# Gated cross attention with a mixture of experts: the edge tiles' softmax work in two parts by stacks

**Profiler page.** One profiled execution on the slowest core, in us unless ns is written; L12 is line 12 of the kernel. 1 busy time (PEld: TensorE's weight loads), 2 busy tenths in 40 slices (PEclk: granted clock), 3 DMA queues, 4 the chain that ended last, 5 costly groups with the idle time before them and its releaser, 6 DMA issues. The chain is left out here.

```text
span 659.0 us, 10489 instructions
## 1 busy us (share of the span) xinstructions
PE 582.8 (88%) x3232; PEld 457.9 (69%) x3232; DVE 420.6 (64%) x872; ACT 290.7 (44%) x549; POOL 197.3 (30%) x187
## 2 busy tenths in 40 slices
PE   3637888889869896988969999999999999999997
PEld 3526655556546664654658888888888888888886
DVE  5497658764887659655755757657475674756454
ACT  3444596446844494637604234242243423334222
POOL 4183035300560036100022432323233242342333
PEclk9777998899999899979979999999999999999999
DMA  5882425333442526272221220212203122031220
GB/s 172 182 223 75 109 59 146 71 98 85 109 106 72 126 50 158 45 244 55 50 101 33 71 81 11 97 64 81 80 0 106 54 81 80 1 112 48 88 75 32
DMA packets 43585, 58.13 MB, mean 88 GB/s; under 512 B 8448, under 2 KB 25856, under 8 KB 43520
## 3 DMA queue, kind: packets, MB, share of 16 engines
q1 hardware_dynamic: 42592, 56.16, 31.1%
q10 hardware_dynamic: 960, 1.57, 1.0%
HBM read 33.13 MB, written 6.11 MB: 60 GB/s over the span
## 5 line engine op out<-in xcount | busy, mean ns | idle before, releaser
L1257 POOL TENSOR_TENSOR hl<-sg,hh 128x512 fp32r<-128x512 f32 x72 | 93.6, 1301 | 219.2 <-ACT hh L1302 219.2
L581 ACT ACTIVATE ex<-sT 128x512 f32<-128x512 f32 (+1 forms) x160 | 92.5, 593 | 95.6 <-PE sT L998 74.3
L1296 ACT ACTIVATE sg<-pg 128x512 f32<-128x512 f32 x72 | 43.1, 598 | 181.6 <-PE pu L1590 181.5
L1605 PE MATMUL py<-split,hh 128*128 128x256 f32 x576 | 113.9, 282 | 0.0
L683 DVE TENSOR_REDUCE mx<-smax 128x2 f32<-128x308 f32 x187 | 81.5, 473 | 32.6 <-PE smax L953 31.5
L1605 PEld LDWEIGHTS py<-split,hh 128*128 128x128 f32 x576 | 93.4, 189 | 3.4 <-POOL hl L1257 0.3
L1590 PE MATMUL pu<-x2h,split 128*128 128x512 f32 x288 | 90.6, 396 | 0.0
L1590 PE MATMUL pg<-x2h,split 128*128 128x512 f32 x288 | 90.3, 395 | 0.0
L1605 PE MATMUL py<-split,hl 128*128 128x256 f32 x288 | 80.7, 282 | 0.0
L1590 PEld LDWEIGHTS pu<-x2h,split 128*128 128x128 f32 x288 | 54.1, 188 | 13.1
L1435 DVE TENSOR_TENSOR sg<-cwb,sg 128x512 f32<-128x512 f32 x64 | 56.9, 890 | 9.4 <-DMA cwb<-cwt_d 6.8
(11 more groups left out here) (163 smaller groups left out, 962.7 us busy)
## 6 DMA issues: line engine op xcount, KB each, us to landing
cwb<-cwt_d SPq DMA_DIRECT2D x64, 256.0 KB, 3.4
qs<-qh SPq DMA_DIRECT2D x56, 128.0 KB, 2.5
ks<-km SPq DMA_DIRECT2D x16, 231.0 KB, 3.4
qs<-ql SPq DMA_DIRECT2D x28, 128.0 KB, 2.6
at<-rden_d SPq DMA_DIRECT2D x56, 64.0 KB, 2.3
out<-x SPq DMA_DIRECT2D x7, 512.0 KB, 4.4
wx<-in_wx SPq DMA_DIRECT2D x9, 384.0 KB, 7.0
x<-in_x SPq DMA_DIRECT2D x3, 1024.0 KB, 13.5
```

The lines of the kernel that those rows point to most:

```text
L581: nc.scalar.activation(ex[:, g % 2, i % 5, q0:HALF], ST[i % 2][:, q0:HALF], ACT.Exp).then_inc(exp_s, 1)
L1257: nc.gpsimd.tensor_tensor(hl[:, i % R, :], sg[:, i % R, :], hh[:, i % R, :], ALU.subtract).then_inc(hl_done, 1)
L1296: nc.scalar.activation(sg[:, i % R, :], PG[i % RG][:], ACT.Silu).then_inc(sg_s, 1)
L1605: return nc.tensor.matmul(PY[j // 2][:, (j % 2) * D:(j % 2 + 1) * D], ha[:, i % R, j * P:(j + 1) * P], wa[:, e, 2 * C * I:XW], start=first ...
```

**Starting point.**

| | before |
|---|---|
| median of 3 runs | 659.81 us |
| profiled execution | 660.77 us, span 659.0 us |
| PE busy | 582.8 us (88%) |
| DVE busy | 420.6 us (64%) |
| ACT busy | 290.7 us (44%) |
| POOL busy | 197.3 us (30%) |
| granted clock of TensorE, 40 to 55 us | 0.52 |
| the same, 62 to 100 us | 1.00 |
| TensorE busy, 62 to 100 us | 34.19 of 38.00 us |
| TensorE busy, 240 to 262 us | 17.29 of 22.00 us |

**Reference program.**

```python
x = x + tanh(g_xattn) * attention(ctx, ctx, layernorm(x))
x = x + tanh(g_ffn) * ffn(layernorm(x))
# attention
scores = q @ k.T + rel          # rel = bias[q, clip(q - k, -4, 4) + 4], bias = q @ p_params
scores = where(q >= k, scores, -1e30)
out = softmax(scores) @ v       # then @ Wo.T
# ffn: router picks 4 of 8 experts, plus a shared one
y = sum_e cw[e] * (silu(x @ Wg[e]) * (x @ Wu[e])) @ Wd[e] + shared(x)
```

**Change tried.**

- The work on both edge tiles is cut by stacks in two halves. The first half (stacks 0 to 3, the first 8 heads) is done where it was done before; the second half's maximum of tile 1 and its subtractions come after the next unit's first rows: VectorE takes the maximum at step 5 of h = 0, GpSimd subtracts behind it, and TensorE waits for that at steps 10 and 14.
- GpSimd builds both tables in a row and subtracts no maximum between them; tile 0's table is written in two halves. At the start tile 1 is worked on ahead of tile 0, and the scores come in that order.
- The residual of a batch's first half moves from step 19 of h = 1 to step 0 of the next h = 0, behind the statistics of the next x.
- The denominators' round trip through DRAM comes ahead of the new keys' in SyncE's queue; the reciprocals move from step 9 to step 7, and in the last batch's h = 0 the divisions stand at steps 13 and 14, not at step 19.

```diff
@@ -194,7 +195,11 @@
...
-        return (p // (2 * NG)) + 2 * (p % 2)
+        return 1 - p // (2 * NG) + 2 * (p % 2)
+    def half_stacks(part):
+        return slice(part * NSTK // 2, (part + 1) * NSTK // 2)
@@ -329,8 +334,6 @@
...
                 sp.dma_start(kept[32 * j + HD:32 * j + 32, 0:2, :], kept[32 * j:32 * j + HD, 2:4, :]).then_inc(shift_in, 16)
-            if new_keys is not None:
-                keys_out(new_keys)
             sp.wait_ge(rden_s, u + 1)
@@ -340,6 +343,7 @@
...
             if new_keys is not None:
+                keys_out(new_keys)
                 keys_in(new_keys)
@@ -427,25 +431,30 @@
...
-        def near(b, start):
-            def subtract0():
-                pool.wait_ge(sadd_s, 4 * b + 2)
-                keys = sx[:, 0, :, 0:PAIR].rearrange("p s (j k) -> p s j k", j=2)[:, :, :, 0:P]
-                largest = mx[:, 0, :].rearrange("p (j s) -> p s j", j=2).unsqueeze(3).broadcast_to([P, NSTK, 2, P])
-                nc.gpsimd.tensor_tensor(keys, keys, largest, ALU.subtract).then_inc(sub0_s, 1)
-            for i, (dt, band, width) in enumerate(((d0, "band0", P), (d1, "band1", 32))):
-                n = 6 * b + 3 * i
-                pool.wait_ge(sx_s, 16 * b + 8 * (i + 1))
-                if i == 0 and not start:
-                    pool.wait_ge(sadd_s, 4 * b)
-                if not (i == 0 and start):
-                    pool.wait_ge(d_s, 3 * b + i)
+        def table(i, heads):
+            dt, band, width = ((d0, "band0", P), (d1, "band1", 32))[i]
+            many = heads.stop - heads.start
+            nc.gpsimd.tensor_tensor(
+                dt[:, heads, :].rearrange("p h (a r) -> p h a r", r=4),
+                relr[:, heads, :].unsqueeze(2).broadcast_to([P, many, width // 4, 4]),
+                con(band).rearrange("p (a r) -> p a r", r=4).unsqueeze(1).broadcast_to([P, many, width // 4, 4]),
+                ALU.mult).then_inc(d_s, 1)
+        def tables(b, start):
+            for o, i in enumerate((1, 0) if start else (0, 1)):
+                n = 6 * b + 3 * o
+                pool.wait_ge(sx_s, 16 * b + 8 * (o + 1))
+                if o == 0 and not start:
+                    pool.wait_ge(sadd0_s, 4 * b)
+                    pool.wait_ge(sadd1_s, 3 * b)
+                if not (o == 0 and start):
+                    pool.wait_ge(d_s, 4 * b + 2 * o)
                 pool.nop().then_inc(waited, 1)
...
                 nc.gpsimd.tensor_copy(relc[:].rearrange("p (s j) d -> p s j d", j=2), src).then_inc(relc_s, 1)
-                pool.wait_ge(relc_s, 2 * b + i + 1)
+                pool.wait_ge(relc_s, 2 * b + o + 1)
                 rot = con("rot").rearrange("p (r d) -> p r d", r=4).unsqueeze(1).broadcast_to([P, H, 4, DIST])
@@ -455,31 +464,54 @@
...
                 pool.wait_ge(rel_step, n + 3)
-                nc.gpsimd.tensor_tensor(
-                    dt[:].rearrange("p h (a r) -> p h a r", r=4),
-                    relr[:].unsqueeze(2).broadcast_to([P, H, width // 4, 4]),
-                    con(band).rearrange("p (a r) -> p a r", r=4).unsqueeze(1).broadcast_to([P, H, width // 4, 4]),
-                    ALU.mult).then_inc(d_s, 1)
-                if i == 0 and not start:
-                    subtract0()
-            pool.wait_ge(d_s, 3 * b + 2)
-            nc.gpsimd.tensor_tensor(d1[:], d1[:], con("causal1").unsqueeze(1).broadcast_to([P, H, 32]),
-                                    ALU.add).then_inc(d_s, 1)
-            if start:
-                subtract0()
-        def tile1_rest(b):
-            keys = sx[:, 1, :, 0:PAIR].rearrange("p s (j k) -> p s j k", j=2)
-            largest = mx[:, 1, :].rearrange("p (j s) -> p s j", j=2).unsqueeze(3)
-            pool.wait_ge(sadd_s, 4 * b + 4)
+                if i == 0:
+                    table(0, slice(0, H // 2))
+                    if not start:
+                        table(0, slice(H // 2, H))
+                else:
+                    table(1, slice(0, H))
+                    pool.wait_ge(d_s, 4 * b + (1 if start else 3))
+                    nc.gpsimd.tensor_tensor(d1[:], d1[:], con("causal1").unsqueeze(1).broadcast_to([P, H, 32]),
+                                            ALU.add).then_inc(d_s, 1)
+        def stacks(i, part):
+            half = half_stacks(part)
+            keys = sx[:, i, half, 0:PAIR].rearrange("p s (j k) -> p s j k", j=2)
+            return keys, mx[:, i, :].rearrange("p (j s) -> p s j", j=2)[:, half].unsqueeze(3)
+        def whole_keys(i, part, done):
+            keys, largest = stacks(i, part)
+            nc.gpsimd.tensor_tensor(keys[:, :, :, 0:P], keys[:, :, :, 0:P],
+                                    largest.broadcast_to([P, NSTK // 2, 2, P]), ALU.subtract).then_inc(done, 1)
+        def early_stacks(b):
+            pool.wait_ge(sadd1_s, 3 * b + 1)
+            pool.wait_ge(sadd0_s, 4 * b + 2)
             pool.nop().then_inc(waited, 1)
-            nc.gpsimd.tensor_tensor(tp[:, :, 0:K1].rearrange("p (s j) k -> p s j k", j=2), keys[:, :, :, P:KL],
-                                    largest.broadcast_to([P, NSTK, 2, K1]), ALU.subtract).then_inc(tp_s, 1)
-            half = slice(NSTK // 2, NSTK)
-            nc.gpsimd.tensor_tensor(keys[:, half, :, 0:P], keys[:, half, :, 0:P],
-                                    largest[:, half].broadcast_to([P, NSTK // 2, 2, P]), ALU.subtract).then_inc(tp_s, 1)
+            whole_keys(0, 0, sub0_s)
+            short_keys(b, 0)
+        def short_keys(b, part):
+            pool.wait_ge(sadd1_s, 3 * b + 2 + part)
+            pool.nop().then_inc(waited, 1)
+            keys, largest = stacks(1, part)
+            heads = slice(part * H // 2, (part + 1) * H // 2)
+            nc.gpsimd.tensor_tensor(tp[:, heads, 0:K1].rearrange("p (s j) k -> p s j k", j=2), keys[:, :, :, P:KL],
+                                    largest.broadcast_to([P, NSTK // 2, 2, K1]), ALU.subtract).then_inc(tp_s, 1)
+        def late_stacks(b, ahead):
+            if ahead:
+                pool.wait_ge(xn_s, TU * (2 * b + 3))
+            pool.wait_ge(sadd0_s, 4 * (b + 1))
+            pool.wait_ge(sadd1_s, 3 * (b + 1))
+            pool.nop().then_inc(waited, 1)
+            for i in range(2):
+                whole_keys(i, 1, late_s)
+            short_keys(b, 1)
@@ -488,9 +520,11 @@
...
                 values(NW0 + NWORK * (b - 1) + V_USE)
+            if h == 0:
+                late_stacks(b, ahead)
             if h == 1 and ahead:
-                near(b + 1, False)
-                tile1_rest(b + 1)
+                tables(b + 1, False)
+                early_stacks(b + 1)
                 pool.wait_ge(st_ps, NI * (u + 1))
@@ -500,8 +534,9 @@
...
         values(4)
-        near(0, True)
-        tile1_rest(0)
+        tables(0, True)
+        early_stacks(0)
+        table(0, slice(H // 2, H))
         batches(pool, unit)
@@ -595,6 +630,7 @@
...
                         act.wait_ge(tp_s, 2 * (b + 1))
+                        act.wait_ge(late_s, 2 * (b + 1))
                     if i >= M0 and i - M0 < NM and m_tile(0, i - M0) < 2:
@@ -687,33 +723,36 @@
...
-        def over(ap, n):
-            return ap.rearrange("p (j s) -> p s j", j=2).unsqueeze(3).broadcast_to([P, NSTK, 2, n])
-        def tile0(b, part):
-            keys = sx[:, 0, :, 0:PAIR].rearrange("p s (j k) -> p s j k", j=2)[:, :, :, 0:P]
-            if part == 0:
-                dve.wait_ge(d_s, 3 * b + 1)
-                nc.vector.tensor_tensor(keys, keys, by_stack(d0[:]), ALU.add).then_inc(sadd_s, 1)
-            else:
-                dve.wait_ge(sadd_s, 4 * b + 1)
-                nc.vector.reduce_max(mx[:, 0, :].rearrange("p (j s) -> p s j", j=2), keys, AX_X).then_inc(sadd_s, 1)
-        def tile1(b, part):
+        def largest(i, half):
+            return mx[:, i, :].rearrange("p (j s) -> p s j", j=2)[:, half]
+        def tile0(b, part, start=False):
+            half = half_stacks(part)
+            keys = sx[:, 0, half, 0:PAIR].rearrange("p s (j k) -> p s j k", j=2)[:, :, :, 0:P]
+            dve.wait_ge(d_s, 4 * b + (3 if start else 1) + part)
+            nc.vector.tensor_tensor(keys, keys, by_stack(d0[:])[:, half], ALU.add).then_inc(sadd0_s, 1)
+            dve.wait_ge(sadd0_s, 4 * b + 2 * part + 1)
+            nc.vector.reduce_max(largest(0, half), keys, AX_X).then_inc(sadd0_s, 1)
+        def tile1_add(b, start=False):
             keys = sx[:, 1, :, 0:PAIR].rearrange("p s (j k) -> p s j k", j=2)
-            if part == 0:
-                dve.wait_ge(d_s, 3 * b + 3)
-                nc.vector.tensor_tensor(keys[:, :, :, P - DIST:KL], keys[:, :, :, P - DIST:KL],
-                                        by_stack(d1[:, :, 0:K1 + DIST]), ALU.add).then_inc(sadd_s, 1)
-            elif part == 1:
-                dve.wait_ge(sadd_s, 4 * b + 3)
-                nc.vector.reduce_max(mx[:, 1, :].rearrange("p (j s) -> p s j", j=2), keys, AX_X).then_inc(sadd_s, 1)
-            else:
-                dve.wait_ge(sadd_s, 4 * b + 4)
```

(53 more changed lines are left out.)

**Estimate beforehand.** Around each batch turn one chain was taken to bound the kernel: VectorE finishes tile 1 before TensorE transposes the edge tiles. Terms -3.0+1.5-5.5-2.9-2.3-0.5+3.0 gave -9.7 us, about 650; expected 650.5 us, between 645.5 and 656.0.

**Outcome.** The kernel now needs 2.8% less time.

The changed kernel takes 641.22 us (median of 4 runs, 639.8 to 642.59), the kernel before on the same chip 660.0 us: ratio 0.9716, 95% interval 0.9689 to 0.9743. It is 18.8 us faster. 9.3 us were forecast, and the range (645.5 to 656.0) does not hold the time.

A forecast was written before the change was run, and what follows sets the result against it.

The forecast's parts named there:

- forecast -0.5 us: Whole kernel: fewer waits of TensorE leave fewer matmuls at the lower clock, -0.5 us.
- +3.0 us for late edge work: Three later first halves: a half maximum (1.36 us) at step 5 delays maxima TensorE waits for, +1.0 us each.
- -2.3 us for the last division: Last batch: division moved from step 19 to 13 and 14, ahead of the projection that waited 2.3 us: -2.3.
- a risk: Step 7: reciprocals stall VectorE about 1 us for the denominators in six units; part of the 663 us case.
- -5.5 us of waits for the edge tiles: Three turns: half maximum and no wait for tile 1's table nearly close TensorE's 6.1 us of waits: -5.5 us.
- -2.9 of waits for maxima: GpSimd's subtraction leaves the slow division's stretch; half of some 5.6 us of TensorE's waits for maxima goes: -2.9 us.
- forecast -3.0 us and +1.5: Start: VectorE's chain falls from about 9.9 to 7.0 us, -3.0; late halves may hold up step 10, +1.5.
- the forecast's chain: Start, from 42.10 us: tile 1's half maximum and subtraction, tile 0's half addition and maximum, half GpSimd's subtraction: 7.0 us.
- The price: Start: late halves (about 3.7 us of VectorE at step 5, 4.6 us of GpSimd) may hold up step 10: +1.5 us.
- The strongest way to the other side: Late subtractions reach step 10 some 2.5 us late in four batches and reciprocals stall: 663 us; slower given 0.05.

**Why the forecast was right in direction and half of the size.**

**The main cause of the gain.** The change takes VectorE's holds off TensorE, in two places: the edge tiles' part alone (the work in halves and GpSimd's new order) gave 13.5 us (ratio 0.9796, 0.9735 to 0.9857), the divisors' part alone (reciprocals at step 7, their round trip through DRAM ahead of the keys', the last divisions sooner) 5.5 us (0.9917, 0.9886 to 0.9948), the two in one kernel 18.8 us. TensorE gains twice: its idle time fell by 10.5 us, and the busy time of the same 3,232 matmuls by 8.0 us (582.8 to 574.8), since stretches of 4 to 8 us with most of their time at 1.2 GHz, behind its waits, went with the waits.

**The clock: forecast -0.5 us, measured about -8.0.** This is the step that failed most. The prediction counted waits by their length and gave the lower clock half a microsecond, with no working for it. Before, the granted clock was 0.57 over the 4 us stretches from 109, 126, 146, 218 and 262 us and over the 8 us from 286, with a wait of TensorE of 1.1 to 2.5 us shortly ahead of the fall or across it; after, one such stretch is left once the first batch's first half is over, at 122 us. That the clock is a cost of its own was shown on the kernel before: with two waits of the last batch filled, one just ahead of its first half and one at that half's end, by 8 products each whose results nobody reads, the clock stayed at 1.00 and the half took 26.95 us, not 31.17, with every dependency as it was. Over the whole kernel that run gained 3.5 us (0.9947, 0.9908 to 0.9986), since at the kernel's start 26 such products only shifted the fall of the clock. Which waits have a low stretch behind them is not foretold by their length: it was none behind 2.35 us at 191 us, and the divisors' part alone had low stretches where the kernel before had none, at 179 to 187 us for one. The Trainium skill ("TensorE: Matmul & The Clock Gate", "What's actually happening") states that TensorE's default is the slower clock and that activity releases the faster one; both levels are in these traces, and so is the rise under activity: with 26 products from 42.67 us on the clock rose from 0.50 to 1.00 at 48 to 49 us.

**The first halves of the later batches: forecast +3.0 us for late edge work and -2.3 us for the last division, measured -8.6.** The forecast charged each of these halves 1.0 us for a half maximum put at step 5 (1.4 us of VectorE). With the edge part alone, which holds that work, batch 1's half took 38.44 us, not 37.96, and batch 3's 31.78, not 31.17, where TensorE waited 1.43 us for GpSimd's late subtraction; batch 2's half was 1.8 us shorter, one low stretch of the clock less. So the edge work cost 0.5 and 0.6 us in two halves, not 1.0, and gave time in the third. For the last batch the forecast took the whole 2.3 us wait for the divisions off; that wait went, but waits for GpSimd and for maxima (1.15 and 1.51 us) came in, and the half's gain of 3.4 us is all busy time at the higher clock.

The forecast also left a term out: VectorE stood waiting for the broadcast of the reciprocals, 1.37 us in batch 1 and 0.52 in batch 2, and TensorE then waited 2.50 and 1.66 us for maxima and ran most of 4 us at the lower clock behind each. SyncE issued the store that leads to the broadcast 0.03 us behind the end of the reciprocals, and 1.1 us behind the end of the keys' stores ahead of it. With the reciprocals two steps earlier and the round trip ahead of the keys' the broadcast was issued 4.3 us sooner in batch 1, and the whole divisors' part alone took 2.9, 1.1 and 1.8 us off batches 1, 2 and 3. How much the order of the queue gives by itself stays open. The prediction saw this part only as a risk, that the reciprocals would stall VectorE for their input by about 1 us in six units: it did so twice in the changed kernel, for 0.17 and 2.37 us, both in the last batch.

**The three turns: forecast -5.5 us of waits for the edge tiles and -2.9 of waits for maxima, measured -10.6 in all, 9.3 of it idle time and 1.3 busy time.** The first term was right: the waits of 1.39, 2.35 and 2.36 us for tile 1's subtraction became 0.5 us together, 5.6 less. The second was low: the waits for maxima at the turns fell from 5.7 to 1.5 us. The mechanism, GpSimd's subtraction beside VectorE's division, was right, and the runs give it the larger share: with nothing cut in halves, only the subtraction placed behind the divisions and the negated maxima, the kernel gained 8.2 us (0.9876, 0.9808 to 0.9943), 6.4 of them at the turns. The place is what counts: with the subtraction behind the divisions but 0.66 us ahead of the negated maxima (111.82 and 112.48 us) the turns took 2.7 us more and the kernel gained nothing (1.0021, 0.9986 to 1.0055), since that instruction on 128x32 elements took 3.01 us; started 1.06 us behind it (111.31 and 110.25 us) the subtraction disturbed neither.

**The start: forecast -3.0 us and +1.5, measured -3.18 and +3.56.** TensorE's first transposes came at 49.07 us, and the forecast's chain (7.0 us from 42.10 us on) put them at 49.1. That they agree is luck in part. From the half maximum at 41.30 us to the end of GpSimd's half subtraction at 48.86 the chain took 7.6 us, and tile 1's addition (1.10 us), which the forecast's chain lacks, stood ahead of it; what made up for them is that the negation of the maxima took 0.24 us, not 1.70, with GpSimd's 3.64 us table gone from beside it, which the forecast did not see. Counted from that negation the start gained 3.64 us; it began 0.46 us later in the changed kernel's profile, which is scatter of the profiles. The price was wrong, and its place: the late halves (3.9 us of VectorE at step 5, then GpSimd's) did not hold up step 10. VectorE reached the maxima and the low part of x (`xtl`) at steps 6 and 7 late, TensorE waited 1.45 and 0.57 us for them, and its clock was low from 61 to 65 us. Of the 3.56 us 2.0 are idle and 1.6 busy time. Splitting the first batch's tiles is worth nothing as it stands: moving the late VectorE work from step 5 to step 0, into VectorE's idle time, brought 0.6 us back (33.14 us for the half, against 33.75 with the change and 30.19 before) and no difference in time that can be told. What binds there stays open.

**The strongest way to the other side** that the forecast named was late subtractions reaching step 10 some 2.5 us late in all batches. Only batch 3 showed such a wait, of 1.15 us.

**What to carry to other kernels.**

Count a wait of TensorE by its length and by the stretch at the lower clock that may follow it: here 8.0 of 18.5 us were that second part, and it is read as the busy time of the same matmuls before and after. Not every wait has such a stretch behind it, so it belongs into the range of a forecast too. Look at what a long GpSimd instruction runs beside: the same 3.64 us subtraction cost TensorE a wait of 1.9 us, of 3.6 us or of at most 1.1, by what VectorE did beside it. Before the order of a queue is blamed for a late transfer, read what released its first step: here it was issued 0.03 us behind the reciprocals, 1.1 us behind the transfers ahead of it.

**What the runs showed of the hardware.**

- VectorE's division of 128x512 from two SBUF tiles took 2.39 us where it met GpSimd's subtraction and 0.67 to 0.68 where it met no long instruction; the negation of 128x32 took 3.01 us beside that subtraction, 1.70 beside GpSimd's table of 3.64 us, and 0.18 without either. The negation ended as the subtraction did (115.49 and 115.45 us) and as the table did (40.44 and 40.41), the division 0.56 us behind the subtraction (108.17 and 107.61). These ends fit an instruction that stands still and then runs; one slowed in proportion would not end with the other each time. VectorE's maximum of 128x2464 took 2.72 us both beside that subtraction (at 47.45 us) and without it (at 113.94). The Trainium skill ("SBUF — State Buffer", "Who interferes with whom") states that the port pair that VectorE and GpSimd share is an exclusive lock, that a VectorE instruction with two SBUF inputs contends for it with a GpSimd instruction that reads SBUF, that `tensor_scalar` can contend too, and that `tensor_reduce` on trn2 never does. The division, the negation and the maximum above agree with it.
- In the kernel before five low stretches of the granted clock behind the first batch's first half took most of 4 us each, and a sixth most of the 8 us from 286 us on, with TensorE busy for up to all of it (4.00 of 4.00 us at 146 us). What stood ahead was not always one long wait: the one at 126 us followed waits of 1.1 and 0.6 us, while the wait of 2.35 us at 191 us had none behind it.
